# Group norm and gated 5x5 depthwise convolution on one core: statistics three units ahead, one load and one store per unit

### What is the reference?

```python
def _L0_conv_ref(x, kernel, alpha, bias):
    conv = lax.conv_general_dilated(x, kernel[:, :, None, :], window_strides=(1, 1), padding='SAME',
                                    dimension_numbers=('NHWC', 'HWIO', 'NHWC'), feature_group_count=96)
    gate = conv * alpha[0, 0] + bias[0, 0]
    return gate * x + x

def _gn(v, G=32, eps=1e-5):
    g = v.reshape(B_, H_, W_, G, C_ // G)
    m = jnp.mean(g, axis=(1, 2, 4), keepdims=True)
    s = jnp.var(g, axis=(1, 2, 4), keepdims=True)
    return ((g - m) / jnp.sqrt(s + eps)).reshape(v.shape)

x = x + _L0_conv_ref(_gn(x), L0_conv_kernel, L0_conv_alpha, L0_conv_bias)
```

### What does the change do?

VectorE takes all 16 statistics of unit u+3 while unit u is gated, spread over the six gaps, and the coefficients of u+2 are made between the second and the sixth gate. TensorE averages the means of u+2 around pair 1 and the squares around pair 4. Each unit is loaded by one transfer of 2.75 MB, issued when the store of the unit five earlier has landed, and stored by one transfer once its sixth pair is added; the last unit alone is stored in three parts. The layout in HBM loses its chunk axis, which changes no address.

```diff
             def load(u):
                 slot, visit = u % X_SLOTS, u // X_SLOTS
                 if visit:
-                    sp.wait_ge(x_stored[slot][c], visit * 16)
-                jobs = slice(c * CHUNK_JOBS, (c + 1) * CHUNK_JOBS)
-                sp.dma_start(x[:, slot, jobs].rearrange("p n b j -> p (n b j)"),
-                             x_in[u, :, c, :]).then_inc(x_loaded[slot][c], 16)
+                    sp.wait_ge(x_stored[slot], visit * 16)
+                sp.dma_start(x[:, slot].rearrange("p n b j -> p (n b j)"),
+                             x_in[u]).then_inc(x_loaded[slot], 16)
+            def store(u):
+                sp.wait_ge(pair_added, (u + 1) * PAIRS)
+                sp.dma_start(out[u], x[:, u % X_SLOTS].rearrange("p n b j -> p (n b j)")
+                             ).then_inc(x_stored[u % X_SLOTS], 16)
...
-            for u in range(UNITS):
-                ahead = u + X_SLOTS - 1
-                more = u >= 1 and ahead < UNITS
-                if u >= 1:
-                    store(u - 1, 1)
-                if more:
-                    load(ahead, 0)
-                if u >= 1:
-                    store(u - 1, 2)
-                if more:
-                    load(ahead, 1)
-                if u % 2 == 1 and u // 2 + 2 < GROUPS:
-                    load_taps(u // 2 + 2)
-                store(u, 0)
-                if more:
-                    load(ahead, 2)
+            for u in range(UNITS - 1):
+                store(u)
+                if u + X_SLOTS < UNITS:
+                    load(u + X_SLOTS)
+                if u % 2 == 0 and u // 2 + 2 < GROUPS:
+                    load_taps(u // 2 + 2)
+            for c in range(LAST_STORES):
+                store_part(UNITS - 1, c)
...
-            statistics(2, range(0, 9))
+            statistics(2, range(UNIT_IMAGES))
             for u in range(UNITS):
                 near, far = u + 2, u + 3
                 gate(u, 0)
-                if near < UNITS:
-                    statistics(near, range(9, 12))
+                if far < UNITS:
+                    statistics(far, range(0, 3))
                 gate(u, 1)
-                if near < UNITS:
-                    statistics(near, range(12, 16))
-                gate(u, 2)
-                if far < UNITS:
-                    statistics(far, range(0, 2))
-                gate(u, 3)
                 if near < UNITS:
                     subtract_mean(near)
                     square_offsets(near)
                     sum_squares(near)
+                if far < UNITS:
+                    statistics(far, range(3, 5))
+                gate(u, 2)
+                if far < UNITS:
+                    statistics(far, range(5, 8))
+                gate(u, 3)
+                if far < UNITS:
+                    statistics(far, range(8, 11))
                 gate(u, 4)
-                if far < UNITS:
-                    statistics(far, range(2, 5))
-                gate(u, 5)
-                if far < UNITS:
-                    statistics(far, range(5, 9))
                 if near < UNITS:
                     invert_root(near)
...
                     find_shift(near)
+                if far < UNITS:
+                    statistics(far, range(11, 13))
+                gate(u, 5)
+                if far < UNITS:
+                    statistics(far, range(13, 16))
...
                 for p in range(PAIRS):
-                    if 2 <= u + 1 < UNITS and p == 0:
-                        average_squares(u + 1, 0)
+                    if u + 2 < UNITS and p == 1:
+                        average_means(u + 2, 0)
                     if u + 2 < UNITS and p == 4:
-                        average_means(u + 2, 0)
+                        average_squares(u + 2, 0)
                     convolve(u * PAIRS + p)
-                    if 2 <= u + 1 < UNITS and p == 0:
-                        average_squares(u + 1, 1)
+                    if u + 2 < UNITS and p == 1:
+                        average_means(u + 2, 1)
                     if u + 2 < UNITS and p == 4:
-                        average_means(u + 2, 1)
+                        average_squares(u + 2, 1)
```

More of the change, by code:

```diff
@@ L31 @@
 PAIRS = JOBS // 2
-CHUNKS = 3
-CHUNK_JOBS = JOBS // CHUNKS
-CHUNK_PAIRS = CHUNK_JOBS // 2
+LAST_STORES = 3
 RUN = 512 // UNIT_IMAGES
@@ L91, in build @@
         newton_a, newton_b = scratch[:, 1, 0:UNIT_IMAGES], scratch[:, 2, 0:UNIT_IMAGES]
-        x_loaded = [[sem(f"x_loaded{s}_{c}") for c in range(CHUNKS)] for s in range(X_SLOTS)]
-        x_stored = [[sem(f"x_stored{s}_{c}") for c in range(CHUNKS)] for s in range(X_SLOTS)]
+        x_loaded = [sem(f"x_loaded{s}") for s in range(X_SLOTS)]
+        x_stored = [sem(f"x_stored{s}") for s in range(X_SLOTS)]
+        ends_stored = [sem(f"ends_stored{c}") for c in range(LAST_STORES)]
         taps_loaded = [sem(f"taps_loaded{s}") for s in range(W_SLOTS)]
@@ L117, in _, with load, store_part @@
         def _(sp):
-            def load(u, c):
+            def load(u):
                 slot, visit = u % X_SLOTS, u // X_SLOTS
                 if visit:
-                    sp.wait_ge(x_stored[slot][c], visit * 16)
-                jobs = slice(c * CHUNK_JOBS, (c + 1) * CHUNK_JOBS)
-                sp.dma_start(x[:, slot, jobs].rearrange("p n b j -> p (n b j)"),
-                             x_in[u, :, c, :]).then_inc(x_loaded[slot][c], 16)
[L126 to L132, removed]
+                    sp.wait_ge(x_stored[slot], visit * 16)
[5 more added lines that the diff above has]
+                             ).then_inc(x_stored[u % X_SLOTS], 16)
+            def store_part(u, c):
+                sp.wait_ge(pair_added, u * PAIRS + (c + 1) * PAIRS // LAST_STORES)
+                size = JOBS // LAST_STORES
+                sp.dma_start(out[u, :, c * size * JOB:(c + 1) * size * JOB],
+                             x[:, u % X_SLOTS, c * size:(c + 1) * size].rearrange("p n b j -> p (n b j)")
+                             ).then_inc(ends_stored[c], 16)
             def load_taps(group):
@@ L138, in load_taps @@
                              taps_in[group]).then_inc(taps_loaded[group % W_SLOTS], 16)
-            load(0, 0)
+            load(0)
             sp.dma_start(matrices[:], matrices_in).then_inc(constants_loaded, 16)
@@ L144, in _ @@
             sp.dma_start(bias[:], bias_in.to_broadcast([P, 1])).then_inc(constants_loaded, 16)
-            load(0, 1)
-            load(0, 2)
             load_taps(0)
             for u in range(1, X_SLOTS):
-                for c in range(CHUNKS):
-                    load(u, c)
+                load(u)
                 if u == 1:
                     load_taps(1)
-            for u in range(UNITS):
-                ahead = u + X_SLOTS - 1
-                more = u >= 1 and ahead < UNITS
-                if u >= 1:
-                    store(u - 1, 1)
-                if more:
-                    load(ahead, 0)
-                if u >= 1:
-                    store(u - 1, 2)
-                if more:
-                    load(ahead, 1)
-                if u % 2 == 1 and u // 2 + 2 < GROUPS:
-                    load_taps(u // 2 + 2)
-                store(u, 0)
-                if more:
-                    load(ahead, 2)
-            store(UNITS - 1, 1)
-            store(UNITS - 1, 2)
+            for u in range(UNITS - 1):
[3 more added lines that the diff above has]
+                if u % 2 == 0 and u // 2 + 2 < GROUPS:
+                    load_taps(u // 2 + 2)
+            for c in range(LAST_STORES):
+                store_part(UNITS - 1, c)
             for slot in range(X_SLOTS):
-                visits = (UNITS - slot + X_SLOTS - 1) // X_SLOTS
-                for c in range(CHUNKS):
-                    sp.wait_ge(x_stored[slot][c], visits * 16)
+                visits = (UNITS - 1 - slot + X_SLOTS - 1) // X_SLOTS
+                sp.wait_ge(x_stored[slot], visits * 16)
+            for c in range(LAST_STORES):
+                sp.wait_ge(ends_stored[c], 16)
         @block.scalar
@@ L225, in statistics @@
                     if b == 0:
-                        for c in range(CHUNKS):
-                            dve.wait_ge(x_loaded[slot][c], (u // X_SLOTS + 1) * 16)
+                        dve.wait_ge(x_loaded[slot], (u // X_SLOTS + 1) * 16)
                     last = nc.vector.bn_stats(moments[:, u % 2, b].rearrange("p e n -> p (e n)"),
@@ L500, in _lay_out_x @@
                 result[:, :, half * HALF + k, job] = a.transpose(3, 0, 1, 2)
-    return result.reshape(UNITS, P, CHUNKS, CHUNK_JOBS * JOB)
+    return result.reshape(UNITS, P, JOBS * JOB)
 def _lay_out_taps(kernel):
@@ L577 @@
            for n, a in arrays.items()]
-    shape = (UNITS, P, CHUNKS, CHUNK_JOBS * JOB)
+    shape = (UNITS, P, JOBS * JOB)
     out = nc.dram_tensor("out", shape, mybir.dt.float32, kind="ExternalOutput").ap()
```

### What did one profiled run look like?

The page is one execution under the profiler, slowest core; times in us unless marked ns, Lnnn a source line. Parts: engine busy times, 40 slices in busy tenths (PEclk is TensorE's granted clock), DMA queues, the critical chain, the costliest instruction groups (busy, mean ns, idle before and its releaser), DMA issues.

```text
span 1093.0 us, 32329 instructions
## 1 busy us (share of the span) xinstructions
PE 950.8 (87%) x13824; PEld 660.2 (60%) x13824; DVE 940.9 (86%) x1989; ACT 659.1 (60%) x1186; POOL 805.5 (74%) x388
## 2 busy tenths in 40 slices
PE   0889889889889889889889889889889889899897
PEld 0556656566656566556566566656566566666564
DVE  5798898898898898898898898898898898898873
ACT  3565665665765665765665765665755655755661
POOL 0377777777777777777777777777777777777787
PEclk9999999999999999999999999999999999999999
DMA  9599999999999999999999999999999999999744
GB/s 356 215 348 351 339 346 340 344 345 348 344 346 339 348 344 347 342 344 343 348 344 347 344 343 337 350 353 337 350 338 339 348 353 340 344 345 336 278 170 203
DMA packets 60624, 362.73 MB, mean 332 GB/s; under 512 B 7105, under 2 KB 11329, under 8 KB 60481
## 3 DMA queue, kind: packets, MB, share of 16 engines
q1 hardware_dynamic: 60480, 360.67, 90.4%
HBM read 184.49 MB, written 176.16 MB: 330 GB/s over the span
## 4 chain that ended last, share of the span: by engine, by line
DVE 51%; PE 34%; issue 14%; DMA 1%; DVEq 0%; SPq 0%; POOLq 0%; POOL 0%; ACT 0%
DVE moments L228 33%; PE conv L378 31%; DVE t L284 13%; PE averages L345 3%; DVE scratch L261 1%; DVE scratch L266 1%; DVE rstd L271 1%; DVE rstd_raw L257 1%; DMA x<-x_in 1%; DVEq L283 0%; DVE shift L276 0%; POOLq L57 0%; POOL x L462 0%; SPq L123 0%; DVE square_sum L252 0%
## 5 line engine op out<-in xcount | busy, mean ns | idle before, releaser
L462 POOL TENSOR_TENSOR x<-x,t 128x896 f32<-128x896 f32 x384 | 805.3, 2097 | 283.0 <-DVE t L284 282.9
L378 PE MATMUL conv<-g,weights 64*64 64x448 f32 (+1 forms) x12288 | 938.2, 450 | 18.8 <-DVE t L284 18.8
L378 PEld LDWEIGHTS conv<-g,weights 64*64 64x64 f32 x12288 | 631.2, 133 | 277.3 <-issue 114.1
L199 ACT ACTIVATE g<-x,shift,rstd 128x336 f32<-128x336 f32 x1024 | 580.8, 661 | 161.5 <-DVE shift L276 161.5
L284 DVE SCALAR_TENSOR_TENSOR t<-conv,bias_plus_one,g 128x896 f32<-128x896 f32 x384 | 439.5, 1145 | 118.9 <-PE conv L378 118.9
L228 DVE BATCH_NORM_STATS2 moments<-x 128x6 f32<-128x336 f32 x1024 | 447.7, 496 | 4.2 <-DMA x<-x_in 4.2
L192 ACT ACTIVATE std<-averages,eps 128x16 f32<-128x16 f32 x64 | 17.6, 275 | 235.5 <-PE averages L345 235.5
L345 PE MATMUL averages<-moments,matrices 64*64 64x16 f32 x1024 | 49.6, 209 | 113.9 <-DVE moments L228 113.7
L345 PEld LDWEIGHTS averages<-moments,matrices 64*64 64x64 f32 x1024 | 45.3, 136 | 144.6 <-DVE moments L228 121.0
L186 ACT ACTIVATE weights<-taps,tap_scale 128x504 f32<-128x504 f32 x96 | 61.4, 705 | 0.0
L345 PEld LDWEIGHTS averages<-square_sum,matrices 64*64 64x64 f32 x512 | 40.4, 133 | 2.9 <-DVE square_sum L252 2.0
(11 more groups left out here) (10 smaller groups left out, 5.9 us busy)
## 6 DMA issues: line engine op xcount, KB each, us to landing
x<-x_in SPq DMA_DIRECT2D x192, 896.0 KB, 7.9
out<-x SPq DMA_DIRECT2D x192, 896.0 KB, 4.9
taps<-taps_in SPq DMA_DIRECT2D x32, 252.0 KB, 8.0
matrices<-matrices_in SPq DMA_DIRECT2D x1, 64.0 KB, 4.1
masks<-masks_in SPq DMA_DIRECT2D x1, 1.5 KB, 3.9
alpha<-alpha_in SPq DMA_DIRECT2D x1, 0.5 KB, 4.2
bias<-bias_in SPq DMA_DIRECT2D x1, 0.5 KB, 5.1
```

What stands on the lines that cost most here:

```text
L199: last = nc.scalar.activation(g[:, u % G_SLOTS, :, b, 1:1 + PATCHES], x[:, u % X_SLOTS, :, b, :], ACT.Identity, scale=rstd[:, u % 2, b:b + ...
L378: return nc.tensor.matmul(conv[pair % PSUM_PAIRS][into * HALF:(into + 1) * HALF, j, :, first:last], weights[inputs, u // UNITS_PER_GROUP % ...
L462: nc.gpsimd.tensor_tensor(xp, xp, tp, ALU.add).then_inc(pair_added, 1)
```

### How long did it take before?

| | |
|---|---|
| time, median of 3 runs | 1094.95 us (1094.72 to 1095.02) |
| profiled execution: own time, span | 1094.77 us, 1093.0 us |
| PE (TensorE matmul) busy | 950.8 us, 87% |
| DVE (VectorE) busy | 940.9 us, 86% |
| POOL (GpSimd) busy | 805.5 us, 74% |
| ACT (ScalarE) busy | 659.1 us, 60% |
| DMA queue of loads and stores | 360.67 MB, 90.4% of 16 engines' span |
| chain that ended last | DVE 51%, PE 34%, issue 14%, DMA 1% |
| granted TensorE clock, mean | 0.998 |
| GpSimd addition of one pair, x384 | 2097 ns each |

### Did it help?

New time over old: 1.225, so slower.

The changed kernel takes 1341.93 us (median of 4 runs, 1336.85 to 1342.74) against 1094.84 us before (median of 4): 1.225 times as long, 95% interval 1.222 to 1.228. That is 247 us more, far outside the forecast range.

A forecast was written before the change was run, and what follows sets the result against it. The prediction took the serial store-load loop as the bound: 31.2 us per two units, 15.6 plus 0.4 making 16.0 per unit; 0.45 less in 61 units, 27 us, about 2 given back: 1068 us, 8 in 10 within 1038 to 1108.

The forecast's parts named there:

- the mutual wait: TensorE waits for the moments before averaging, then the gates wait for the convolution; claimed removed, from 16.45 us per unit.
- The serial loop of store and load: Load u+5 waits for the whole store of u; one turn spans two units, 31.2 us, 15.6 us per unit.
- the rate of the first 40 us: Loads alone: 359 GB/s at a share of 0.90, 399 GB/s when busy; about 8.3 us to load 2.75 MB.
- The strongest way to a slower kernel: Large transfers at mixed 342 GB/s: 9.4 us each, turn 33.5 us, 1140 us; slower of any kind 0.28.
- the mixed rate of 342 GB/s: DMA engines before the change, moving loads and stores together at a share of 0.95.
- Compute alone could then run near 15.2 us per unit.: VectorE and TensorE without the mutual wait: near 15.2 us per unit, against 16.45 us before.

### Why was the prediction wrong?

The forecast was 1068 us, faster; the kernel took 1342 us. The main cause is the place of the averaging of the means. It stands in TensorE's program ahead of pair 1 of a unit, and the last three statistics that it needs stand in VectorE's program behind the sixth gate of the unit before. TensorE waits 3.27 us for them in each unit, its granted clock falls to 0.50, and it then needs 4.7 us for 30 matmuls of a pair that took 2.5 us before, while VectorE stands idle for 5.34 us. With this order alone, and loads and stores left in chunks, the kernel took 1336.5 us; with the averaging moved to pair 3 in the full change, 1145.9 us.

**"The change removes the mutual wait: the moments are complete a whole unit before they are averaged."** This is the step that failed. The means of unit u+2 are averaged during unit u. The first statistics of unit u+2 are taken a unit earlier, but the averaging needs the last ones. Those are done in unit u-1 behind its last gate, and TensorE is ahead of VectorE: the sixth gate of unit u-1 needs the call of pair 0 of unit u, and the next thing in TensorE's program is the averaging. So TensorE must wait for one gate and three statistics that still lie ahead of VectorE, 2.4 us, plus VectorE's lag behind TensorE, 0.85 us where it was read. The chain through this order is a loop: 12.5 us of VectorE work, from the second gate of a unit to its last statistics, then two averagings and two pairs on TensorE until the second gate of the next unit. With the clock at 0.50 for most of it the second part takes 8.0 us, which gives the measured 20.5 us. Averages of busy time (14.7 and 14.8 us per unit) cannot show such a loop; writing down what stands ahead of each wait in both programs does.

**TensorE's speed was taken as fixed.** The forecast used the full clock throughout, as in the profile of before, where waits of 1.4 us per unit left it at 1.00. The longer wait changed that. Filling it with ten matmuls that nothing reads brought the clock from 0.844 to 0.999 and the time from 1342 to 1194 us, so the low clock costs, and is not only a sign of idleness. With six of them there were units at full clock with a wait of 1.09 us still in place, 17.76 us long. Against 16.45 us before and 20.47 us after, that splits the loss, as an estimate over about 61 units, into some 80 us for the loop itself and some 165 us for the clock, together near the 247 us measured.

The Trainium skill, "TensorE: Matmul & The Clock Gate", section "HAM oscillation — how this bites in real kernels", describes this pattern: a wait that returns in each round of a loop slows the clock again each time, so that the next round starts slow, and it advises reshaping the loop so that TensorE stays busy. The trace agrees, with 0.50 behind the wait of each unit; there the wait was for a DMA, here it is for another engine.

**The serial loop of store and load.** The mechanism was right, and it did not set the measured time: at 20.47 us per unit the loads were early, and no engine waited for them. It does set the time once the averaging is out of the way. The forecast had 8.2 us for a store, 8.3 us for a load, and 14.7 us from the load's landing to the next store. With the averaging at pair 3 these measured 9.63, 9.94 and 14.65 us: 17.1 us per unit rather than 15.6. The term mis-sized is the transfers: 16.5 us for the two, 19.6 us measured. In the changed kernel, where a store and a load hardly overlap, the medians are 8.5 us for a store and 10.0 us for a load, so the load was taken too short, from the rate of the first 40 us; and with the averaging at pair 3 a store goes out while the load ahead of it is still under way, 2.6 us before that load landed in the turn read, and took 9.63 us there. The strongest way to a slower kernel that the forecast named, 16.75 us per unit from the mixed rate of 342 GB/s, is nearer to the measured 17.1 us, and its 1140 us are close to the 1145.9 us of the kernel with the averaging at pair 3; but it is not how this change became slow.

The Trainium skill, "DMA: Bandwidth & Descriptors", section "Anatomy of one DMA — SWDGE (gpsimd) path", fits one transfer by 2.0 us plus its bytes over 436 GB/s. An estimate by that page is 8.3 us for 2.75 MB; the transfers here, from another issuing path, took medians of 8.5 us (stores) and 10.0 us (loads) in the changed kernel, and the measurement decides.

**"Compute alone could then run near 15.2 us per unit."** This was about right, for another kernel: with the new order of statistics, the averaging at pair 3 and the transfers in chunks the time is 1004.7 us, and a step of VectorE follows the same step of the unit before by 15.4, 15.9 and 14.6 us in three neighbouring units. The new order of statistics had this in it; the place of the averaging and the large transfers hid it.

### What carries over to other kernels?

When work is moved earlier on one engine, look at its last piece and not at its first, and at where the consumer's program reads it: in programs that run in order, a wait placed one step too early stalls everything behind it, and placed two pairs later it was gone past the start of the kernel (1342 to 1146 us here). When a stall of TensorE grows, price it at both levels of its clock, since the work behind it can cost nearly twice (4.72 against 2.49 us for the same 30 matmuls here). Parts of a change can hide each other: the large transfers cost nothing clear of the spread of the runs beside the stall, 89 us in the old order, and the difference between 0.92 and 1.04 times the time before once the stall was gone.

### What did the runs show of the hardware?

- The clock did not follow the length of one wait alone. Before, a wait of about 1.4 us in each unit left it at 1.00; after, 3.27 us brought it to 0.50. With six filler matmuls a wait of 1.09 us was followed by a full clock in one unit and by 0.50 in the next. What decides between those two was not tried.
- A DMA share of 0.95 was not the ceiling that it looked like: at the same kind of mixed traffic, 342 GB/s before became 377 GB/s at a share of 0.99 in the kernel with later averages and transfers in chunks (1004.7 us).
- A large store took longer when it was issued soon behind a load. With the averaging at pair 3, a store of 2.75 MB landed in 8.1 us when the load ahead of it had been issued 10.2 us earlier, in 9.63 us at 7.2 us, and in 13.3 us at 4.8 us. In the old order it took 15.95 us when a load of the same size, and one of taps, had been issued about 2 us earlier.
